# AdaLN feed-forward: start order of loads and first products, third pair's order, last tile's accumulation banks

### What is the reference?

```python
h = gelu(cond_128 @ W0 + b0); h = gelu(h @ W1 + b1)
att = softmax(h @ W2 + b2)                                  # (64, 8)
agg_w = einsum('bk,koi->boi', att, weight)                  # one 64 x 64 mixing matrix per batch
agg_b = att @ bias_k
c = einsum('boi,bih->boh', agg_w, x) + agg_b[:, :, None]
y = einsum('bsd,od->bso', c, ffn_weight) + ffn_bias
lo = (c @ lora_A[adapter(b)].T) @ lora_B[adapter(b)].T      # adapter chosen per batch
out = x + y + where(batch has an adapter, lo, 0)
```

### What does the change do?

The first weight block is loaded in four pieces rather than two, two of them from ACT's queue; the conditioning pack is loaded later; the warming matmuls stand in one run of 90; the conditioning matmuls, the softmax chain and the mixing stand behind later products. `up_hi` and the stores that wait for it come after `agg_b_hi`. In the third pair (q = 2) P1 and P2 stand ahead of the mixing of pair 0, which was ahead of P1; the refills of `b_sel` for pair 1 stand ahead of the store of tile 0. In the last pair the split of C21 goes by column halves and the last tile's mixing sums into `group_x` rather than into the two `out_ps` banks.

```diff
 B_BLOCKS = [(0, 0), (1, 0), (0, 1), (1, 1)]
-PIECE_KC = 2
-PIECES = [(b, c) for b in B_BLOCKS for c in range(0, HK, PIECE_KC)]
+PIECES = [(b, c, 1 if b == (0, 0) else 2) for b in B_BLOCKS for c in range(0, HK, 1 if b == (0, 0) else 2)]
...
-WARM = (20, 5, 5, 15)
...
-            sp.dma_start(cond_all[:], cond_pack).then_inc(cond_in, 16)
             load_first(0, 0)
-            load_w(0)
-            load_w(1)
-            load_first(0, 1)
-            sp.dma_start(b2_sb[:], b2.to_broadcast([BATCH, NMIX])).then_inc(b2_in, 16)
-            load_first(0, 2)
-            load_first(0, 3)
             load_w(2)
             load_w(3)
+            load_first(0, 1)
+            sp.dma_start(cond_all[:], cond_pack).then_inc(cond_in, 16)
+            load_first(0, 2)
+            load_w(4)
+            load_w(5)
+            load_first(0, 3)
+            sp.dma_start(b2_sb[:], b2.to_broadcast([BATCH, NMIX])).then_inc(b2_in, 16)
+            load_w(6)
+            load_w(7)
             sp.dma_start(bias_k_sb[:], bias_k).then_inc(bias_k_in, 16)
+            sp.wait_ge(mixw_cleared, 1)
+            for b in range(SLOTS):
+                sp.dma_start(mixw_sb[b * CHAN:(b + 1) * CHAN, :, b, :], mixw).then_inc(mixw_in, 16)
+            load_w(8)
+            load_w(9)
             sp.dma_start(const_all[:], consts).then_inc(const_in, 16)
             sp.dma_start(starts_i[:], starts.to_broadcast([P, NLORA + 1])).then_inc(starts_in, 16)
             sp.dma_start(up_raw[:], up_b).then_inc(up_raw_in, 16)
-            load_w(4)
-            load_w(5)
-            sp.wait_ge(mixw_cleared, 1)
-            for b in range(SLOTS):
-                sp.dma_start(mixw_sb[b * CHAN:(b + 1) * CHAN, :, b, :], mixw).then_inc(mixw_in, 16)
-            load_w(6)
-            load_w(7)
...
                 sp.dma_start(b_sel[BIAS:UP_ROWS, i, :].bitcast(F32), bias_dram).then_inc(bias_in, 16)
                 fill_ranks(i, i, cases[i])
-            sp.wait_ge(wn_summed, WN + 1)
-            for i in range(2):
-                load_x(i, i)
             sp.wait_ge(ws_hi_ready, 1)
             sp.wait_ge(ws_lo_ready, 1)
             for g, part in enumerate((ws_hi, ws_hi, ws_lo)):
                 sp.dma_start(ws_dram[g, :, :].rearrange("c (b o) -> (c b) o", o=P), part[:].bitcast(F32)).then_inc(ws_out, 16)
+            for i in range(2):
+                load_x(i, i)
...
-            def second_tile(q):
-                reload_x(q, 1)
-                refill(q, 1)
-            first_tile(1)
+            reload_blk(1)
+            for i in range(2):
+                refill(1, i)
+            store(0, 0)
...
-                second_tile(q - 1)
+                reload_x(q - 1, 1)
+                if not is_pair(q, PLAIN_PAIRS):
+                    refill(q - 1, 1)
...
+            def z21_high_last(n):
+                act.wait_ge(c21_made, LAST * NPART + (n + 1 - NPART))
+                act.activation(quad(z_hi, "21")[:, n, :], u[:, 2, n, :], ACT.Copy).then_inc(last_hi_ready, 1)
...
+            for n in range(2):
+                b, c, size = PIECES[n]
+                act.dma_start(w_raw[:, RAW[b], c:c + size, :], wa[B_BLOCKS.index(b)][:, c:c + size, :]).then_inc(w_in[n], 16)
             act.wait_ge(warm_ready, 1)
             act.activation(warm[:, 0:1], warm[:, 0:1], ACT.Gelu).then_inc(warmed, 1)
+            x_first_high(0, 0)
+            for n in range(4):
+                w_high(n)
+            x_first_high(0, 1)
+            x_first_high(0, 2)
+            w_high(4)
             act.wait_ge(h1_summed, 1)
             act.activation(h1[:], cond_ps[:, 0:BATCH], ACT.Gelu, bias=cond_part["b0"]).then_inc(h1_ready, 1)
-            x_first_high(0, 0)
+            w_high(5)
+            x_first_high(0, 3)
             act.wait_ge(h2_summed, 1)
             act.activation(h2[:], cond_ps[:, BATCH:2 * BATCH], ACT.Gelu, bias=cond_part["b1"]).then_inc(h2_ready, 1)
-            w_high(0)
-            w_high(1)
-            x_first_high(0, 1)
+            w_high(6)
+            w_high(7)
+            plain_high("11", acc_a, plain_by(0, 0, 1, 0))
             act.wait_ge(top_ready, 1)
             act.activation(expd[:], logits[:], ACT.Exp, bias=neg_top[:, 0:1],
                            accum_out=exp_sum[:, 0:1]).then_inc(exp_ready, 1)
-            x_first_high(0, 2)
-            x_first_high(0, 3)
-            w_high(2)
-            w_high(3)
+            plain_high("21", acc_x, plain_by(0, 1, 1, 0))
             act.wait_ge(diag_ready, 1)
             act.activation(att_t[:], cond_ps[0:NMIX, 192:192 + BATCH], ACT.Copy).then_inc(att_t_ready, 1)
+            w_high(8)
+            w_high(9)
+            act.wait_ge(agg_b_summed, 1)
+            act.activation(agg_b_hi[:], cond_ps[0:BATCH, 0:CHAN], ACT.Copy).then_inc(agg_b_hi_ready, 1)
             act.wait_ge(up_raw_in, 16)
             act.activation(up_hi[:], up_raw[:], ACT.Copy).then_inc(up_hi_ready, 1)
-            w_high(4)
-            w_high(5)
-            act.wait_ge(agg_b_summed, 1)
-            act.activation(agg_b_hi[:], cond_ps[0:BATCH, 0:CHAN], ACT.Copy).then_inc(agg_b_hi_ready, 1)
-            plain_high("11", acc_a, plain_by(0, 0, 1, 0))
-            w_high(6)
-            w_high(7)
-            for n in range(3):
+            for n in range(4):
                 evict_mix(n)
-            plain_high("21", acc_x, plain_by(0, 1, 1, 0))
-            evict_mix(3)
             for n in range(3):
                 sum_wn(n)
...
             t_op_high(T2, 3)
-            for i in (1, 0):
-                t_high(0, i)
...
             act.wait_ge(plain_done, plain_by(1, 1, 0, 1))
             t_op_high(T3, 2)
             sum_wn(5)
+            for i in (1, 0):
+                t_high(0, i)
             t_op_high(T4, 4)
...
             left_high_first("S2", 1, 1)
+            z12_high(1)
             z11_high(1)
-            z12_high(1)
+            copy_p1(PLAIN_PAIRS)
...
+                    for n in range(NPART):
+                        z21_high_last(n)
             all_pairs(act, body)
...
             x_first_low(0, 0)
-            w_low(0)
-            w_low(1)
-            x_first_low(0, 1)
+            for n in range(4):
+                w_low(n)
+            for k in range(1, 3):
+                x_first_low(0, k)
+            w_low(4)
+            w_low(5)
+            x_first_low(0, 3)
+            w_low(6)
...
             dve.tensor_scalar(neg_top[:], top[:], -1.0, None, ALU.mult).then_inc(top_ready, 1)
-            x_first_low(0, 2)
+            z_low(0, "11", acc_a)
+            w_low(7)
             dve.wait_ge(exp_ready, 1)
             dve.reciprocal(exp_inv[:], exp_sum[:]).then_inc(soft, 1)
             dve.wait_ge(soft, 2)
             dve.tensor_scalar(att_rep[:], expd[:].unsqueeze(1).to_broadcast([BATCH, REP, NMIX]),
                               exp_inv[:, 0:1], None, ALU.mult).then_inc(att_ready, 1)
...
                                   ALU.mult).then_inc(diag_ready, 1)
+            z_low(0, "21", acc_x)
+            w_low(8)
+            w_low(9)
+            dve.wait_ge(agg_b_hi_ready, 1)
+            dve.tensor_tensor(agg_b_lo[:], cond_ps[0:BATCH, 0:CHAN], agg_b_hi[:].bitcast(F32),
+                              ALU.subtract).then_inc(agg_b_lo_ready, 1)
             dve.wait_ge(up_hi_ready, 1)
             dve.tensor_tensor(up_lo[:], up_raw[:], up_hi[:].bitcast(F32), ALU.subtract).then_inc(up_lo_ready, 1)
             make_masks()
...
             t_op_low(T1)
             t_op_low(T2)
-            for i in (1, 0):
-                t_low(0, i)
             for i in range(2):
                 blk_low(0, i)
             dve.wait_ge(wn_summed, 1)
             dve.tensor_copy(a_rep[:], a_sum[:, 0:1].to_broadcast([LR, P])).then_inc(a_rep_ready, 1)
             t_op_low(T3)
...
             left_sum(PLAIN_PAIRS, "S4")
+            left_low(PLAIN_PAIRS, "S2")
             for h in range(NH):
                 add_x(0, 0, h)
+            z_low(1, "12", u[:, 0, :, :])
             z_low(1, "11", u[:, 1, :, :])
-            left_low(PLAIN_PAIRS, "S2")
-            z_low(1, "12", u[:, 0, :, :])
-            blk_low(1, 0)
+            make_c11(PLAIN_PAIRS)
             for h in range(NH):
                 add_x(0, 1, h)
+            blk_low(1, 0)
+            for i in (1, 0):
+                t_low(1, i)
...
                 more = not is_pair(q, LAST)
+                if is_pair(q, PLAIN_PAIRS):
+                    z_low(1, "21", u[:, 2, :, :])
+                    left_low(q, "A22")
+                    z_low(1, "22", c22_raw[:])
+                    blk_low(1, 1)
+                    left_low(q, "S1")
+                    left_low(q, "S4")
+                    make_u2(q)
+                    add_x(1, 0, 0)
+                    left_sum(q + 1, "S1")
+                    left_sum(q + 1, "S3")
+                    make_u3(q)
+                    add_x(1, 0, 1)
+                    z_low(q, "11", u[:, 1, :, :])
...
                     make_c21(q, 0)
+                    z21_low_last(0)
```

(169 more changed lines are left out.)

### What did one profiled run look like?

The page is one execution under the profiler, slowest core; times in us unless marked ns, Lnnn a source line. Parts: engine busy times, 40 slices in busy tenths (PEclk is TensorE's granted clock), DMA queues, the critical chain, the costliest instruction groups (busy, mean ns, idle before and its releaser), DMA issues.

```text
span 433.0 us, 9683 instructions
## 1 busy us (share of the span) xinstructions
PE 420.6 (97%) x3131; PEld 405.1 (94%) x3131; DVE 319.8 (74%) x604; ACT 159.7 (37%) x302; POOL 2.5 (1%) x12
## 2 busy tenths in 40 slices
PE   5999998999999999999999999999999999999996
PEld 4999996989999999999999999999999999999994
DVE  2897975578696886869687786868678686958665
ACT  4697944214141322424142332514233241413311
POOL 2000000000000000000000000000000000000000
PEclk8899998999999999999999999999999999999999
DMA  7998762855447474463738454463736446374455
GB/s 236 344 332 227 235 175 59 261 158 176 140 167 183 136 227 148 156 170 109 200 114 236 139 188 138 123 202 113 224 136 203 136 139 193 126 190 136 142 165 206
DMA packets 37535, 76.74 MB, mean 177 GB/s; under 512 B 15096, under 2 KB 17308, under 8 KB 37520
## 3 DMA queue, kind: packets, MB, share of 16 engines
q1 hardware_dynamic: 37520, 76.55, 57.7%
HBM read 57.76 MB, written 18.77 MB: 177 GB/s over the span
## 4 chain that ended last, share of the span: by engine, by line
PE 83%; DMA 9%; DVE 3%; ACT 2%; SPq 2%; issue 1%; DVEq 0%; ACTq 0%
PE group_a L1193 37%; PE group_x L1193 27%; PE out_ps L1221 9%; PE out_ps L1228 3%; DMA wn_sb<-in_w_rows 2%; PE group_a L1166 2%; DMA out<-xo 2%; DMA raw<-in_x_t 2%; PE group_x L1166 1%; DMA w_raw<-in_wa 1%; DMA ws_scratch<-ws_lo 1%; DMA b_sel<-ws_scratch 1%; PE t_ps L1210 1%; PE spare_ps L1210 1%; DVE xo L934 1%
## 5 line engine op out<-in xcount | busy, mean ns | idle before, releaser
L1193 PE MATMUL group_a<-wa_hi,xs 128*128 128x268 f32 x896 | 175.8, 287 | 0.0
L1193 PEld LDWEIGHTS group_a<-wa_hi,xs 128*128 128x128 f32 x896 | 143.4, 188 | 1.9
L1193 PE MATMUL group_x<-wa_hi,xs 128*128 128x268 f32 x672 | 132.5, 287 | 0.0
L1193 PE MATMUL group_a<-wa_lo,xs 128*128 128x268 f32 x448 | 128.2, 286 | 0.0
L1193 PEld LDWEIGHTS group_x<-wa_hi,xs 128*128 128x128 f32 x672 | 107.5, 188 | 0.7
L1193 PE MATMUL group_x<-wa_lo,xs 128*128 128x268 f32 x336 | 96.2, 286 | 0.0
L628 ACT ACTIVATE xs<-raw 128x512 fp32r<-128x512 f32 x84 | 52.5, 625 | 96.4 <-PE group_x L1193 58.7
L1193 PEld LDWEIGHTS group_a<-wa_lo,xs 128*128 128x128 f32 x448 | 84.5, 189 | 1.8
L1193 PEld LDWEIGHTS group_x<-wa_lo,xs 128*128 128x128 f32 x336 | 63.3, 188 | 0.7
L636 ACT ACTIVATE z_hi<-u 128x536 fp32r<-128x536 f32 x45 | 29.3, 654 | 93.2 <-PE out_ps L1228 82.3
L864 DVE TENSOR_TENSOR xs<-raw,xs 128x512 fp32r<-128x512 f32 x84 | 57.5, 684 | 1.4 <-ACT xs L628 1.4
(11 more groups left out here) (129 smaller groups left out, 453.0 us busy)
## 6 DMA issues: line engine op xcount, KB each, us to landing
xo<-in_x SPq DMA_DIRECT2D x32, 512.0 KB, 3.7
out<-xo SPq DMA_DIRECT2D x30, 512.0 KB, 2.7
b_sel<-up_scratch SPq DMA_DIRECT2D x64, 192.0 KB
raw<-in_x_t SPq DMA_DIRECT2D x36, 256.0 KB, 4.5
raw<-in_x_t SPq DMA_DIRECT2D x14, 512.0 KB, 5.4
w_raw<-in_wa SPq DMA_DIRECT2D x8, 536.0 KB, 7.7
wn_sb<-in_w_rows SPq DMA_DIRECT2D x8, 512.0 KB, 5.8
mix_scratch<-mix SPq DMA_DIRECT2D x1, 1024.0 KB, 7.2
```

What stands on the lines that cost most here:

```text
L1193: mm = pe.matmul(group[:, part, 0:PART], xs[:, place, x_part, own], w_part[:, c, cols], start=(c == 0 and k == 0), stop=(c == HK - 1 and k ...
```

### What were the times without the change?

| | |
|---|---|
| time, median of 3 runs | 435.41 us (434.39 to 437.03) |
| profiled execution, its own time | 434.7 us |
| its span | 433.0 us |
| PE busy | 420.6 us (97%) |
| PEld busy | 405.1 us (94%) |
| DVE busy | 319.8 us (74%) |
| ACT busy | 159.7 us (37%) |
| idle of PE, 66 to 92 us | 3.15 us |
| idle of PE, 92 to 418 us | 0.0 us |
| DMA traffic over the span | 76.74 MB, mean 177 GB/s |

### Did it help?

The edit cost 1.5% of the run time.

The changed kernel takes 441.63 us (median of 4 runs, 440.31 to 442.97) beside 435.4 us for the kernel before: ratio 1.015, 95% interval 1.0127 to 1.0173. The profiled execution took 440.31 us and its span is 438.5 us, 5.5 us more than before.

A forecast was written before the change was run, and what follows sets the result against it. PE was taken to bound the kernel. Terms: +1 (plain products later) - 3.1 (b_sel waits) - 1.8 (slow clock) - 1.0 (tail) = -4.9 us, so about 430.5 us, range 426.0 to 435.5.

The forecast's parts named there:

- So only the head and the tail can change: Whole kernel: PE idles nowhere between 92 and 418 us, so gains or losses can come only before and after that.
- now cover the wait for the row sums: Third pair: P1 and P2, 6 us of work, hide PE's wait for the row sums in b_sel, 2.1 us.
- The old waits for `b_sel` (3.1 us): PE's waits for b_sel: 2.1 us covered by P1 and P2, the other 1.0 us gone with the earlier refill.
- the slow clock after them (1.8 us): PE clock of 0.93 over 26 us, right after the idle time for b_sel: 1.8 us gained.
- The head's 4 us lead: Kernel start: products start near 8 us at full clock, some 4 us ahead by 20 us; plain products end 1 us later.
- the forecast one: Second product of pair 1: PE arrives at about 40 us and waits until about 45 for a split behind a weight-row load.
- The tail gives 1.0 us: Last tile: banks of its own and a split in halves remove the 0.8 us wait and a little more, 1.0 us.
- The slower case: Head: row load about 8 us later, PE idles, then half clock; +9 instead of +1, about 438.5 us; slower: chance 0.08.

### Why was the prediction wrong?

The main cause, shown: placing P1 and P2 of the third pair ahead of the mixing of pair 0 made the kernel slower. With the mixing put back ahead of P1 on PE alone, and everything else left changed, the kernel took 435.95 us instead of 441.63; with the third pair's order put back on every queue it took 435.0 us; before the change it took 435.4 us. The mixing is the head of a chain: it completes the tile that is then stored, the store frees the place into which the next x is loaded, and behind both in SP's queue stands the load of `raw` for the next pair. After the change it starts at 75.4 us instead of 66.0, so the x addition began at 90.86 us instead of 81.90 and the sum of `raw` at 93.99 us instead of 85.58, while the products of the third pair came at their old time or earlier (P6 at 79.77 us instead of 80.95). PE waited 0.9 us at a mixing and 3.3 us at P3, which could not start until DVE, in its order, had done that addition and that sum, and then ran 3.4 us at half clock.

Point by point:

- **"So only the head and the tail can change", and P1 and P2 of the third pair, placed ahead of the mixing, "now cover the wait for the row sums".** This step failed. The wait was covered: nothing waits for `b_sel` any more, and with P1, P2 and that mixing done the two kernels are level (-0.3 us), although the plain products end 3.5 us later. But the sum counted the move as free. It looked at what the moved mixing waits for and not at what waits for the mixing. From 80 us to the fourth pair's P1 the changed kernel takes 25.6 us, the kernel before 19.9.
- **The old waits for `b_sel` (3.1 us) and the slow clock after them (1.8 us) go.** Right, but only in part through the move: with the changed head and tail and the old order of the third pair these waits were 1.1 us and the clock from 66 to 92 us was 1.00. That the new order brings an idle time and a slow clock of its own was not in the sum. The new order alone, on the kernel before, took 438.22 us: its stall outweighs the waits that it removes.
- **The head's 4 us lead arises and is lost at the second product of pair 1, which waits for a weight-row load.** Right in kind, mis-sized. The lead was 3.9 us when the first product ended. Pair 1's second product began at 47.2 us, not 45, and the plain products ended 3.5 us later than before, not 1 us. One wait came a product earlier than forecast (3.8 us at the first product of pair 1, for a split that stands on ACT behind the eviction of the fourth mixing). Behind it stood the forecast one: with the fourth mixing moved one product ahead, the second product waited 3.0 us for the split behind the weight-row load, began at 46.88 us, and the time was the same, 441.62 us.
- **The tail gives 1.0 us, from banks of its own for the last tile.** Wrong, about 0.2 us. From the start of the last mixing to the end of the last addition it takes 5.53 us instead of 5.72. The last tile's additions now wait 1.06 us for their x, reloaded into the place of a tile stored just before. The wait for the banks is gone, and the load now ends last.
- **The slower case (438.5 us: the row load comes 8 us later, and PE idles for it and then runs at half clock)** had the right kind of danger, an idle PE and a slow clock after it, in the wrong place: it put the whole loss at the plain products. Their 3.5 us delay was real and cost nothing in the end, since the time with the changed head and the old third pair is 435.0 us.

What stays open: how much of the stall each load makes by itself. Moving the store of tile 0 ahead of the second refill of `b_sel` gave 2.65 us back (438.98 us); with the mixing early, the same refills ahead of the store cost nothing clear of noise (435.95 us). Letting DVE make the sum that P3 waits for (u3) ahead of the late addition only moved the wait (441.04 us). Issuing the loads of `raw` earlier, from ACT's queue, landed them no earlier and gave 440.8 us, so it says nothing on it.

### What carries over to other kernels?

Before moving work later behind other work, list what it releases, not only what it waits for: here a mixing that completes a tile, whose store frees a buffer. From the end of that tile's mixing to the addition that reads the reloaded buffer it took some 13 us. A wait of 2 us covered in one place is no gain if the same move slides a store and load chain by 9 us against the products that need it. And when one wait of an engine is shortened, look at the second chain that ends just behind it, before counting the gain.

### What did the runs show unexpectedly?

Raw loads issued 1.6 us earlier from a second engine's queue landed later: DVE began on them at 93.09 us instead of 92.44, and the issuing ACT stood still 3.6 us, some 1.7 before and the rest behind two issues of 0.34 and 1.47 us. In the changed kernel the clock was low after two waits of PE (0.67 over 4.4 us after 3.8 us of waiting, 0.50 over 3.4 us after 3.3 us), and in the kernel before after one of 2.1 us (0.50 from 70.72 to 72.40 us). It did not fall in every run: with the raw loads early, PE waited 5.9 us in four pieces from the third pair's P5 to the fourth pair's P1, the longest 2.4 us, and its clock from 66 to 110 us stayed at 1.00.
